# Head of a graph-and-transformer kernel: edge histogram in 40 blocks of ten columns with swapped matmul operands, key maxima one group later, three layers written out instead of looped

## The chip, the cores and the metric

The kernel runs on one core of one Trainium2 chip. The metric is the device time of one execution in microseconds (us); lower is better. PE is TensorE, DVE is VectorE, ACT is ScalarE, POOL is GpSimd, SP is the engine that issues DMAs. PEld is TensorE's weight load.

## The reference, cut to what matters

```python
xn = _layernorm(x, axis=-1)                       # x is 3125 x 256
x = x + _L0_gnn_ref(xn, edge_index, W, b) + _L0_mix_ref(xn[None], ...)[0]
x = x + _L0_ffn_ref(_layernorm(x, axis=-1)[None], ...)[0]

# _L0_gnn_ref: 50000 edges (src, dst) and a loop per node
deg  = jax.ops.segment_sum(ones, dst, num_segments=N)    # the histogram
norm = rsqrt(deg)[src] * rsqrt(deg)[dst]
out  = leaky_relu(segment_sum(norm[:, None] * h[src], dst) + b)

# _L0_mix_ref: 4 layers
for i in range(4):
    h = _layernorm(x, ln1_g[i], ln1_b[i])
    x = x + _linear_attn(h, ...)    # q softmax over the head, k softmax over the nodes
    h = _layernorm(x, ln2_g[i], ln2_b[i])
    x = x + gelu(h @ W1[i] + b1[i]) @ W2[i] + b2[i]
```

`_L0_ffn_ref` is a mixture of 8 experts with one expert a token and a capacity.

## The kernel before, in words

The 3125 nodes are T = 25 tiles of P = 125 rows, in G = 5 groups of TG = 5 tiles. A float operand is kept as two f16 parts, high (made by ACT) and low (made by DVE).

The head does two jobs at once. The first is the degree of each node, a histogram over 400 columns of 128 edges. A node number is split into high part (0 to 24) and low part (0 to 124); for a column, one-hot matrices of both are made (128 x 25 in `OHH`, 128 x 125 in `OHD` or `OHA`) and PE multiplies them into one bank of PSUM, `deg`. In the kernel before there are 20 blocks of HB = 20 columns in HBUF = 3 buffers. DVE's `block` makes 13 one-hots of 125 with one comparison (L1299, 128x1638) and 20 of 25 with another (L1302, 128x520). ACT's `block` makes the other 7: seven squares (L805, 128x125 each) and one Relu over all (L808, 128x875). PE's `block` (L1953) waits for both, and loads the 125-wide one-hot as weights with the 25-wide one moving. Five blocks lie between the statistics of x (`norm_all`: five of L1282, then a block, in turn), the other fifteen are spread over the groups, three each.

The second job is the first layer norm and what needs it. For each group DVE scales five tiles (L1331, `ZN`), PE transposes each (`z1_t`, L1714, into `PT[0]` or `PT[1]` in turn), ACT makes the high part (`z1_hi`, L729) and DVE the low part (`z1_low`, L1074). After the group's three blocks, `km` multiplies the group by the key weights in four steps `u` (L1704: two matmuls of 375 or 250 columns, into two banks in turn) and DVE takes the maximum of each (L1069). In group 1 PE also does the bias products of layer 0 (`biases`, L1670 and on, two of six parts a block). Each engine runs its own list in the order written, and waits on counting semaphores. After the head, PE puts a start maximum into a row (`head`, L1723) and `keys(0)` begins; its third tile waits until DVE has turned `deg` into 1/sqrt (`degrees`).

The four layers are `layer(l)` (`mid`: close the context sums, fold them into the output weights, attention of the first group; then five `body` calls, the middle two of them in an inner loop) and `keys(l + 1)`. DVE, ACT and PE each run the first three in a hardware loop over `l`, the fourth is written behind it. SP's list of weight loads is a loop of its own, POOL's gather is a loop over layers and groups.

At the start POOL fills some thirty constants and then gives `const_done`; ACT's first block and DVE's statistics wait for it.

Of the kernel before, what the change touches and what calls it, by code (L numbers as in the profile page):

```python
# [4 lines left out]
def build(nc, A, out):  # L5
# [3 lines left out]
    ALU = mybir.AluOpType  # L9
# [15 lines left out]
    P = 125  # L25
# [31 lines left out]
    Z1_AT = ((0, 1), (2, 3), (4,))  # L57
    HQ = len(Z1_AT)
    HA = 7
    HD = EI - HA  # L60
    HBUF = 3
# [36 lines left out]
    assert len(QN_AHEAD) + len(QN_AT) == TG and T * P == N and G * TG == T and EI * L * G == EW and CP <= 512  # L98

    ctx = ExitStack()  # L100
    with ctx:
# [109 lines left out]
        HB = EI  # L211
# [6 lines left out]
        C1 = HLB[:, 2 * CHUNK * 2 * D:2 * CHUNK * 2 * D + 2 * KD * 129].bitcast(f32).rearrange("p (k n) -> p k n", k=KD)  # L218
        TH = HLB[0:P, 0:2 * CHUNK * 2 * D].rearrange("p (b j n) -> p b j n", b=2, j=CHUNK)
# [339 lines left out]
        def _(pool):  # L559
# [6 lines left out]

            step(pool.memset(ID[:, :], 0.0))
# [22 lines left out]
            step(pool.memset(ZR[:, :], 0.0))  # L590
# [3 lines left out]
            step(pool.iota(IOTA[:, :], [[1, 128]], base=0, channel_multiplier=0, allow_small_or_imprecise_dtypes=True))  # L594
# [9 lines left out]
            pool.wait_ge(const_done, 1)  # L604
# [97 lines left out]
        def _(act):  # L702
# [175 lines left out]
            with act.Fori(0, L - 1) as l:  # L878
                layer(l)
                keys(l + 1)  # L880
# [74 lines left out]
        def _(dve):  # L955
# [317 lines left out]

            def norm_all(ch, loaded):

                fill(0)
                for t in range(T):
                    if loaded and t % TG == 0:
                        if t:
                            block(t // TG - 1, (t // TG - 1) % HBUF)  # L1280
# [7 lines left out]
                if loaded:  # L1288
                    block(G - 1, (G - 1) % HBUF)
# [36 lines left out]
            ch0.end()  # L1326
            kv_split(0)
# [17 lines left out]
            def degrees():  # L1345
                dve.wait_ge(deg_mm, 1)
# [812 lines left out]
```

## Time and profile before

| | us |
|---|---|
| median of 3 runs | 1666.51 (1664.59 to 1668.48) |
| the profiled execution's own time | 1666.28 |
| its span (first to last instruction) | 1664.3 |
| head, to the first scaled tile | 34.38 |
| head, first scaled tile to the last key maximum | 83.85 |
| last context matmul of one layer to the first of the next body | 21 to 26 |

The page gives busy time of each engine and the chain of work that ended last. The timeline lists instructions in order, each with its start, its time (of a merged run of x instructions: the time from the first's start to the last's end) and the idle time before it. The windows give busy time and the granted TensorE clock (PEclk) in stretches of time; 1.00 is 2.4 GHz, 0.50 is 1.2 GHz.

### The profile page before, as it was taken

To read this page: it belongs to the slowest core of one execution; us is meant where nothing else is said; L and a number is where in the kernel's file an instruction comes from. 1 tells how busy PE (TensorE), PEld (TensorE's weight loads), DVE (VectorE), ACT (ScalarE), POOL (GpSimd) and SP (SyncE) were. 2 spreads that over 40 slices of the span, in tenths; PEclk is the share of its full clock that TensorE was granted. 3 is DMA by queue.
4 is the path that set the end of the run, shared out by engine and by line. 5 is a ranking of instruction groups with operands and counts; after the bars stand their busy time and mean duration, and the time that the engine had idled before them with its cause. 6 is when DMAs were issued, how large, how long until landed. Compare 5 with 4: busy or idle time off the path is not lost.

```text
span 1664.3 us, 36088 instructions
## 1 busy us (share of the span) xinstructions
PE 1431.1 (86%) x11853; PEld 1166.9 (70%) x11853; DVE 1215.2 (73%) x3717; ACT 803.9 (48%) x1817; POOL 672.9 (40%) x816
## 2 busy tenths in 40 slices
PE   4878789999997999999889999997998988389995
PEld 3655567887775887777767787775887877357774
DVE  7457878887686788867678887677777658647774
ACT  6556554444463444545355444465554411166672
POOL 2000354455500444451034444502555513538896
PEclk9959989999997999999989999998999997589998
DMA  5000431122310111121112112300225233265431
GB/s 138 1 26 27 135 122 52 54 63 65 90 52 2 59 56 54 57 68 55 53 34 62 50 51 61 90 11 23 61 62 136 60 46 109 71 196 132 135 104 28
DMA packets 70810, 114.57 MB, mean 69 GB/s; under 512 B 20290, under 2 KB 50822, under 8 KB 70648
## 3 DMA queue, kind: packets, MB, share of 16 engines
q0 software_dynamic: 33936, 68.55, 15.1%
q1 hardware_dynamic: 36712, 43.97, 9.2%
q8 instruction: 89, 1.46, 0.4%
q14 instruction: 73, 0.60, 0.1%
HBM read 97.25 MB, written 17.78 MB: 69 GB/s over the span
## 4 chain that ended last, share of the span: by engine, by line
PE 58%; DVE 21%; ACT 9%; issue 9%; DVEq 1%; POOL 1%; DMA 0%; POOLq 0%; ACTq 0%; SPq 0%
PE PA L1644 23%; PE PH L1644 18%; PE PC L1938 3%; ACT HFB L781 2%; PE PH L1953 1%; DVE ZN L994 1%; ACT HHB L778 1%; PE PT L1714 1%; DVE HLB L1180 1%; DVE HLB L1597 1%; PE PT L1815 1%; PE PT L1794 1%; PE PA L1704 1%; PE PC L1756 1%; ACT HFB L926 1%
## 5 line engine op out<-in xcount | busy, mean ns | idle before, releaser
L640 POOL DMA_INDIRECT GB<-node_table,IB x400 | 395.7, 989 | 91.0 <-issue 72.2
L1644 PE MATMUL PH<-Z2B,W1H 128*128 128x250 f16 (+2 forms) x1536 | 350.0, 316 | 26.9 <-DVE Z2B L1171 16.6
L638 POOL TENSOR_TENSOR PPAD<-PPAD 128x1 f32<-128x1 f32 x200 | 46.8, 234 | 586.9 <-PE PC L1938 577.0
L1644 PE MATMUL PA<-W2H,HHB 128*125 128x256 f16 (+1 forms) x928 | 253.4, 273 | 1.1 <-ACT ZN L938 0.5
L1644 PE MATMUL PA<-W2H,HLB 128*125 128x256 f16 (+1 forms) x928 | 252.9, 273 | 0.0
L1644 PE MATMUL PA<-W2L,HHB 128*125 128x256 f16 (+1 forms) x928 | 252.9, 273 | 0.0
L1644 PE MATMUL PH<-Z2B,W1L 128*128 128x375 f16 (+2 forms) x768 | 242.1, 315 | 0.0
L1644 PEld LDWEIGHTS PH<-Z2B,W1H 128*128 128x128 f16 x1536 | 142.3, 99 | 116.3 <-issue 28.7
L767 ACT ACTIVATE Z2B<-PT 128x250 f16<-128x250 f32 x100 | 34.5, 379 | 365.5 <-PE PT L1815 365.2
L778 ACT ACTIVATE HHB<-PH,B1C 128x375 f16<-128x375 f32 (+1 forms) x320 | 168.0, 525 | 73.3 <-PE PH L1644 72.4
L1180 DVE TENSOR_TENSOR HLB<-HFB,HHB 128x375 f16<-128x375 f32 (+1 forms) x320 | 150.6, 480 | 26.9 <-ACT HFB L781 26.5
L781 ACT ACTIVATE HFB<-PH,B1C 128x375 f32<-128x375 f32 (+1 forms) x320 | 166.3, 520 | 0.2 <-DVE HLB L1180 0.2
L1644 PEld LDWEIGHTS PA<-W2H,HHB 128*125 128x125 f16 (+1 forms) x928 | 126.6, 136 | 4.2 <-DVE HLB L1597 2.5
L1644 PEld LDWEIGHTS PA<-W2L,HHB 128*125 128x125 f16 (+1 forms) x928 | 126.5, 136 | 0.3
L1644 PEld LDWEIGHTS PA<-W2H,HLB 128*125 128x125 f16 (+1 forms) x928 | 126.5, 136 | 0.0
L1186 DVE SCALAR_TENSOR_TENSOR X<-PA,X 125x256 f32<-125x256 f32 (+1 forms) x100 | 41.9, 419 | 98.6 <-PE PA L1644 98.6
L1644 PEld LDWEIGHTS PH<-Z2B,W1L 128*128 128x128 f16 x768 | 76.0, 99 | 40.0 <-issue 4.1
L1938 PE MATMUL PC<-OH,GB 128*128 128x96 f16 x1600 | 101.0, 206 | 2.6 <-DVE RF L1023 2.6
L1938 PEld LDWEIGHTS PC<-OH,GB 128*128 128x128 f16 x1600 | 89.8, 98 | 9.1 <-issue 4.3
L1644 PE MATMUL PA<-KVH,ZB 128*125 128x512 f16 x272 | 93.9, 387 | 0.0
L1597 DVE TENSOR_TENSOR HLB<-HFB,HHB 128x496 f16<-128x496 f32 x64 | 48.2, 770 | 51.7 <-ACT HHB L919 51.1
L1644 PE MATMUL PH<-QOH,ZB 128*125 128x256 f16 x400 | 83.4, 280 | 0.0
(319 smaller groups left out, 3465.1 us busy)
## 6 DMA issues: line engine op xcount, KB each, us to landing
AB<-in_L_ffn_w SPq DMA_DIRECT2D x8, 1024.0 KB, 8.7
ZB<-in_L_ffn_w SPq DMA_DIRECT2D x8, 1024.0 KB, 8.7
GB<-node_table,IB POOLq DMA_INDIRECT x400, 2.8
SW<-in_L_mix_W SPq DMA_DIRECT2D x4, 1024.0 KB, 8.5
HHB<-in_L_mix_W SPq DMA_DIRECT2D x4, 1024.0 KB, 5.6
dispatched<-OH POOLq DMA_DIRECT2D x16, 249.9 KB, 6.0
QTB<-dispatched SPq DMA_DIRECT2D x8, 451.5 KB
X<-in_x SPq DMA_DIRECT2D x5, 560.0 KB
```

The source lines that it names most:

```text
L638: pool.tensor_tensor(PPAD[:, 2 + q:3 + q], PPAD[:, 0:1], PPAD[:, 1:2], ALU.add)
L640: pool.indirect_dma_start(out=GB[:, s, i, :], out_offset=None, in_=TAB, in_offset=bass.IndirectOffsetOnAxis(ap=IB[:, 2 * q + i:2 * q + i + ...
L767: act.activation(Z2H[:, :, j * P:(j + 1) * P], halves(PT[j % 2][:, 0:2 * P]), ACT.Copy).then_inc(t2_hi, 1)
L778: act.activation(HH[:, f, t0 * P:(t0 + tn) * P], PH[u % 2][:, 0:tn * P], ACT.Gelu, scale=1.0 / WS, bias=B1C[:, f:f + 1]).then_inc(hh_done, 1)
L781: act.activation(HF[:, u % RING, 0:tn * P], PH[u % 2][:, 0:tn * P], ACT.Gelu, scale=1.0 / WS, bias=B1C[:, f:f + 1]).then_inc(gelu_done, 1)
L926: act.activation(HE[:, f % 3, :], PH[f % 2][:, 0:CP], ACT.Relu, scale=1.0 / WS, bias=EB1[:, ds(e * NF + f, 1)]).then_inc(er_done, 1)
L994: dve.tensor_scalar(dst, t, MV[:, j, 0:1], NT[:, 0, j:j + 1], ALU.subtract, ALU.mult).then_inc(done, 1)
L1180: dve.tensor_tensor(HL[:, f, cols], HF[:, u % RING, 0:tn * P], HH[:, f, cols], ALU.subtract).then_inc(hl_done, 1)
L1186: dve.scalar_tensor_tensor(tile(g, j), PA[(j + 1) % 2][0:P, 0:D], 1.0 / WS, tile(g, j), ALU.mult, ALU.add).then_inc(x2_done, 1)
L1597: dve.tensor_tensor(HL[:, f, 0:CP], HE[:, f % 3, :], HH[:, f, 0:CP], ALU.subtract).then_inc(ehl_done, 1)
L1644: ins = pe.matmul(o, st(a, c), mv(b, c), start=(start and n == 0), stop=(stop and n == 3 * k - 1), **kw)
L1938: ins = pe.matmul(PC[q // 2 % 2][:, h * W:(h + 1) * W], GB[:, s, i, c:c + 128], OH[:, 2 * q + i, :], start=(h + q % 2 + i + part == 0), st ...
```

## The change

- The histogram is made in 40 blocks of HB = 10 columns in HBUF = 4 buffers: HA = 2 columns on ACT and 8 on DVE in each. Ten blocks (HG = 2 after each group's statistics) come before the groups, then HS = 6 in each group.
- PE loads the 25-wide one-hot as weights and moves the 125-wide one. `deg` becomes 25 x 125; it is copied to SBUF by DVE and transposed back by PE ahead of `head`.
- One transpose follows each of the first five blocks of a group. DVE's `z1_low` comes one block later than it did. `ZN` and `ZN2` are used in turn.
- `km` of a group runs in the next group, one step behind each of its blocks 1 to 4; that of the last group stands at the end. The bias products go to group 2, one part a block.
- POOL makes IOTA and ZR first and gives `const_done` once there and once at the end, as before.
- The loop over the first three layers on DVE, ACT and PE is written out. The inner loop over two groups stays, and so do SP's and POOL's loops.

```diff
-    Z1_AT = ((0, 1), (2, 3), (4,))
-    HQ = len(Z1_AT)
-    HA = 7
-    HD = EI - HA
-    HBUF = 3
+    HB = 10
+    HA = 2
+    HD = HB - HA
+    HBUF = 4
+    HG = EW // (4 * G * HB)
+    HS = 3 * HG
...
+        DEG = C1[0:T, 0, 0:P]
...
+            step(pool.iota(IOTA[:, :], [[1, 128]], base=0, channel_multiplier=0, allow_small_or_imprecise_dtypes=True))
+            step(pool.memset(ZR[:, :], 0.0))
+            pool.sem_inc(const_done, 1)
...
-            for n in range(G):
+            for n in range(G * HG):
                 block(n, n % HBUF)
+            act.wait_ge(const_done, 2)
             kv_split(0)
             for g in range(G):
-                for c in range(HQ):
-                    n = G + g * HQ + c
+                for c in range(HS):
+                    n = G * HG + g * HS + c
                     block(n, n % HBUF)
-                    for j in Z1_AT[c]:
-                        z1_hi(g, g * TG, j)
+                    if c < TG:
+                        z1_hi(g, g * TG, c)
...
-            with act.Fori(0, L - 1) as l:
+            for l in range(L - 1):
                 layer(l)
                 keys(l + 1)
...
+            def blocks(g):
+                for n in range(g * HG, (g + 1) * HG):
+                    block(n, n % HBUF)
...
             for g in range(G):
                 for j in range(TG):
                     t = g * TG + j
-                    dve.tensor_scalar(ZN[:, j, :], X[:, t, :], MV0[:, t, 0:1], HNT[:, 0, T + t:T + t + 1], ALU.subtract,
+                    if g >= 2 and j == 0:
+                        dve.wait_ge(t1_mm, (g - 1) * TG)
+                    dve.tensor_scalar((ZN, ZN2)[g % 2][:, j, :], X[:, t, :], MV0[:, t, 0:1], HNT[:, 0, T + t:T + t + 1], ALU.subtract,
                                       ALU.mult).then_inc(z1_done, 1)
-                for c in range(HQ):
-                    n = G + g * HQ + c
+                for c in range(HS):
+                    n = G * HG + g * HS + c
                     block(n, n % HBUF)
-                    for j in Z1_AT[c]:
-                        z1_low(g, g * TG, j)
-                for u in range(2 * KD):
-                    km(g, g, u)
+                    if c >= 1 and c <= TG:
+                        z1_low(g, g * TG, c - 1)
+                    if g >= 1 and 1 <= c <= 2 * KD:
+                        km(g - 1, g - 1, c - 1)
+            for u in range(2 * KD):
+                km(G - 1, G - 1, u)
...
+            dve.wait_ge(deg_mm, 1)
+            dve.tensor_copy(DEG, PH[0][0:T, 0:P]).then_inc(deg_mm, 1)
             biases(0)
...
-            deg = PH[0][0:P, 0:T]
-            pe.matmul(deg, ZR[:, 0:P], ZR[:, 0:T], start=True, stop=False, skip_group_check=True)
+            deg = PH[0][0:T, 0:P]
+            pe.matmul(deg, ZR[:, 0:T], ZR[:, 0:P], start=True, stop=False, skip_group_check=True)
...
-                    ins = pe.matmul(deg, o, OHH[:, b, i, 0:T], start=False, stop=False, skip_group_check=True)
+                    ins = pe.matmul(deg, OHH[:, b, i, 0:T], o, start=False, stop=False, skip_group_check=True)
...
             for g in range(G):
-                for c in range(HQ):
-                    n = G + g * HQ + c
-                    for j in Z1_AT[c]:
-                        z1_t(g, g * TG, j)
+                for c in range(HS):
+                    n = G * HG + g * HS + c
+                    if c < TG:
+                        z1_t(g, g * TG, c, (ZN, ZN2)[g % 2])
                     block(n, n % HBUF)
-                    for part in range(2 * c, 2 * c + 2) if g == 1 else ():
-                        biases(0, part)
-                for u in range(2 * KD):
-                    km(0, g, g, u)
+                    if g >= 1 and 1 <= c <= 2 * KD:
+                        km(0, g - 1, g - 1, c - 1)
+                    if g == 2:
+                        biases(0, c)
+            for u in range(2 * KD):
+                km(0, G - 1, G - 1, u)
...
                 if first:
+                    pe.wait_ge(deg_mm, 2)
+                    pe.transpose(PH[0][0:P, 128:128 + T], DEG, ID[0:T, 0:T]).then_inc(deg_mm, 1)
                     head(l, 0)
                     head(l, 1)
...
-            with pe.Fori(0, L - 1) as l:
+            for l in range(L - 1):
                 layer(l)
                 keys(l + 1)
```

## Rows read from the trace of the kernel before

**Rows 1.** The page: the chain that ended last, by engine.
```profile
PE 58%; DVE 21%; ACT 9%; issue 9%; DVEq 1%; POOL 1%; DMA 0%; POOLq 0%; ACTq 0%; SPq 0%
```

**Rows 2.** Windows of the head: length, busy of each engine, clock, DMA.
```profile
12.37:34.38 22.01, 11.68 (x101) 11.18 (x101) 20.75 (x82) 16.96 (x46) 1.79 (x1) 1.00 0.53 144
...
49.36:73.22 23.86, 21.11 (x122) 17.93 (x122) 9.04 (x22) 10.77 (x29) 0.00 (x0) 1.00 0.00 1
73.22:88.19 14.97, 11.09 (x78) 8.76 (x78) 9.04 (x21) 10.60 (x29) 0.00 (x0) 0.57 0.00 1
...
103.17:118.23 15.06, 11.45 (x79) 9.26 (x79) 9.12 (x23) 7.70 (x21) 0.00 (x0) 0.50 0.01 2
```

**Rows 3.** Timeline of the start: constants, statistics and first blocks.
```profile
7.51 0.57 DVE L1321 CAST Z2B<-GB 128x800 f16<-128x800 f32 x1
...
12.26 2.14 ACT L805 ACTIVATE HLB<-IOTA,GB 128x125 f16<-128x125 f16 x7 [3.98 <-POOL OH L603]
...
12.37 1.73 DVE L1282 BATCH_NORM_STATS2 CN<-X 125x6 f32<-125x256 f32 x5
...
14.02 0.99 DVE L1299 TENSOR_TENSOR HHB<-IOTA,Z2B 128x1638 f16<-128x1638 f16 x1
14.43 0.94 ACT L808 ACTIVATE HLB<-HLB 128x875 f16<-128x875 f16 x1
14.93 0.42 DVE L1302 TENSOR_TENSOR HLB<-IOTA,Z2B 128x520 f16<-128x520 f16 x1
15.27 2.12 ACT L805 ACTIVATE HLB<-IOTA,GB 128x125 f16<-128x125 f16 x7
```

**Rows 4.** Timeline: key maxima of groups 0 and 1, and the next scaling.
```profile
46.29 1.21 PE L1704 MATMUL PA<-ZB,KVH 128*128 128x375 f16 x4
...
47.12 0.87 DVE L1069 TENSOR_REDUCE KM<-PA 128x1 f32<-128x375 f32 x2 [2.37 <-PE PA L1704]
...
48.57 0.87 DVE L1069 TENSOR_REDUCE KM<-PA 128x1 f32<-128x375 f32 x2 [0.58 <-PE PA L1704]
49.36 1.70 DVE L1331 TENSOR_SCALAR ZN<-X,CN,QTB 125x256 f32<-125x256 f32 x5
...
71.90 0.71 PE L1704 MATMUL PA<-ZB,KVH 128*128 128x375 f16 x4 [0.23 <-DVE KM L1069]
```

**Rows 5.** Timeline of PE: four transposes, and two parts of the bias products.
```profile
39.55 1.07 PE L1714 MATMUL PT<-ID,ZN 125*128 125x125 f32 x4
...
60.90 3.55 PE L1670 MATMUL PC<-VEC,SW 128*128 128x1 f32 x16
```

**Rows 6.** Timeline of PE: 256 columns against 125-wide weights, in a body.
```profile
300.06 0.27 PE L1644 MATMUL PA<-W2L,HHB 128*125 128x256 f16 x1
300.17 0.27 PE L1644 MATMUL PA<-W2H,HLB 128*125 128x256 f16 x1
```

**Rows 7.** Timeline of PE where the layer loop ends: last context, closing matmuls.
```profile
1123.27 0.22 PE L1756 MATMUL PC<-VH,HFB 125*128 125x129 f16 x1
1123.32 0.28 PE L1736 MATMUL PC<-ZR 128*128 128x129 f16 x2
```

**Rows 8.** Timeline of PE from closing matmuls to a layer's first body.
```profile
203.79 0.28 PE L1736 MATMUL PC<-ZR 128*128 128x129 f16 x2
...
226.05 0.81 PE L1644 MATMUL PH<-Z2B,W1H 128*128 128x375 f16 x2 [1.12 <-DVE Z2B L1171]
...
507.43 0.22 PE L1756 MATMUL PC<-VH,HFB 125*128 125x129 f16 x1
...
510.75 0.37 PE L1736 MATMUL PC<-ZR 128*128 128x129 f16 x2 [3.10 <-issue]
...
533.68 0.81 PE L1644 MATMUL PH<-Z2B,W1H 128*128 128x375 f16 x2 [1.13 <-DVE Z2B L1171]
...
815.77 0.22 PE L1756 MATMUL PC<-VH,HFB 125*128 125x129 f16 x1
841.36 0.81 PE L1644 MATMUL PH<-Z2B,W1H 128*128 128x375 f16 x2 [1.13 <-DVE Z2B L1171]
```

More of the change, by code:

```diff
@@ L97, in build @@
     CLEAN_AT = 3
-    assert len(QN_AHEAD) + len(QN_AT) == TG and T * P == N and G * TG == T and EI * L * G == EW and CP <= 512
+    assert HS >= TG + 1 > 2 * KD and EW == 4 * G * HG * HB and len(QN_AHEAD) + len(QN_AT) == TG and T * P == N and G * TG == T and EI * L * G == EW and CP <= 512
     ctx = ExitStack()
@@ L589, in _ @@
             step(pool.memset(GBR[:, :], 0.0))
-            step(pool.memset(ZR[:, :], 0.0))
             step(pool.memset(PPAD[:, :], 0.0))
@@ L603, in _ @@
             pool.memset(OH[:, :, :], 0.0).then_inc(const_done, 1)
-            pool.wait_ge(const_done, 1)
+            pool.wait_ge(const_done, 2)
             pool.wait_ge(neg_done, 2)
@@ L1279, in norm_all @@
                         if t:
-                            block(t // TG - 1, (t // TG - 1) % HBUF)
+                            blocks(t // TG - 1)
                         dve.wait_ge(loaded[t // TG], 32)
@@ L1288, in norm_all @@
                 if loaded:
-                    block(G - 1, (G - 1) % HBUF)
+                    blocks(G - 1)
                     dve.tensor_scalar(VR[:, 0, :], MV0[:, :, 1], EPS, None, ALU.add)
@@ L1326, in _ @@
             ch0.end()
+            dve.wait_ge(const_done, 2)
             kv_split(0)
@@ L1345, in degrees @@
             def degrees():
-                dve.wait_ge(deg_mm, 1)
+                dve.wait_ge(deg_mm, 3)
                 cd = Chain(dve, d_head, 0, NEWTON + 1, after=LN + 1)
-                newton(cd, PH[0][0:P, 0:T], 1.0, DNT, DNI)
+                newton(cd, PH[0][0:P, 128:128 + T], 1.0, DNT, DNI)
                 dve.tensor_scalar(DO[:, :], DNT[:, 0, :], 1.0 / TS, None, ALU.mult)
@@ L1465, in layer @@
                 body(l, G - 1, l * G + G - 1, final, last=True, ahead=False)
-            with dve.Fori(0, L - 1) as l:
+            for l in range(L - 1):
                 layer(l)
@@ L1706, in km, with z1_t @@
                 ins.then_inc(km_mm, 1)
-            def z1_t(g, n0, j):
+            def z1_t(g, n0, j, z=ZN):
                 n = n0 + j
@@ L1713, in z1_t @@
                 for h in range(KD):
-                    ins = pe.transpose(PT[j % 2][:, h * P:(h + 1) * P], ZN[:, j, h * 128:(h + 1) * 128], ID[0:P, 0:P])
+                    ins = pe.transpose(PT[j % 2][:, h * P:(h + 1) * P], z[:, j, h * 128:(h + 1) * 128], ID[0:P, 0:P])
                 ins.then_inc(t1_mm, 1)
@@ L1952, in block @@
                     o = OHD[:, b, i, 0:P] if i < HD else OHA[:, b, i - HD, :]
-                    ins = pe.matmul(deg, o, OHH[:, b, i, 0:T], start=False, stop=False, skip_group_check=True)
+                    ins = pe.matmul(deg, OHH[:, b, i, 0:T], o, start=False, stop=False, skip_group_check=True)
                 ins.then_inc(hist_mm, 1)
-            for n in range(G):
+            for n in range(G * HG):
                 block(n, n % HBUF)
+            pe.wait_ge(const_done, 2)
             for g in range(G):
-                for c in range(HQ):
-                    n = G + g * HQ + c
-                    for j in Z1_AT[c]:
-                        z1_t(g, g * TG, j)
+                for c in range(HS):
+                    n = G * HG + g * HS + c
+                    if c < TG:
+                        z1_t(g, g * TG, c, (ZN, ZN2)[g % 2])
                     block(n, n % HBUF)
-                    for part in range(2 * c, 2 * c + 2) if g == 1 else ():
-                        biases(0, part)
-                for u in range(2 * KD):
-                    km(0, g, g, u)
-            pe.matmul(deg, ZR[:, 0:P], ZR[:, 0:T], start=False, stop=True, skip_group_check=True).then_inc(deg_mm, 1)
+                    if g >= 1 and 1 <= c <= 2 * KD:
[4 more added lines that the diff above has]
+                km(0, G - 1, G - 1, u)
+            pe.matmul(deg, ZR[:, 0:T], ZR[:, 0:P], start=False, stop=True, skip_group_check=True).then_inc(deg_mm, 1)
             def own(t):
@@ L1991, in keys @@
                     if first and t == 2:
-                        pe.wait_ge(deg_mm, 2)
+                        pe.wait_ge(deg_mm, 4)
                     kv(l, t, t % 2)
@@ L2050, in _ @@
             keys(0, first=True)
-            with pe.Fori(0, L - 1) as l:
+            for l in range(L - 1):
                 layer(l)
```

2 lines of the change are left out of this document (removed).

## The prediction, on record before the result

> **What bounds the kernel now.** I read the page's chain first: PE is 58% of it, DVE 21%, and 9% is time in which an engine waited for nothing that the profile shows [rows 1]. The change touches two places, so I read the windows of the head, then its timeline, then PE's timeline at each passage from one layer to the next.
>
> In the head no engine is full: a group without bias products takes 15.0 us, in which PE is busy 11.1, ACT 10.6 and DVE 9.0 [rows 2]. The group with them takes 23.86, with PE at 21.1 [rows 2]. So it is the order of waits that sets the head, not a busy share. The start is bound by DVE: 20.75 of 22.01 us [rows 2], and it begins late, since DVE was through with the edges at 8.08 and its statistics begin at 12.37, behind POOL's last constant [rows 3].
>
> At the layers, PE stands still after the last context matmul: 507.43, then nothing until 510.75, with "issue" as the cause [rows 8]. Where the loop ends instead, the same two instructions are 0.05 us apart [rows 7]. So the idle time belongs to the jump back.
>
> **The start.** DVE's statistics begin at 8.1 instead of 12.37: gain 4.3. What it needs is x: DMA moved 208 GB/s in the first 12.37 us [rows 2], 1.7 MB by 8.1 us, which is more than the edges and the first of five parts of x (0.65 MB each). Each of DVE's comparisons takes, from start to next start, 0.91 us for 1638 elements and 0.34 for 520 [rows 3]: 0.51 ns an element and 0.075 fixed. The new ones, 8 x 126 = 1008 and 10 x 26 = 260, then take 0.59 and 0.21: 0.80 a block, against 1.25 for twice the columns. Ten new blocks in this stretch are 8.0 against 6.25, loss 1.7. ACT's block was 3.01 [rows 3]; with two squares (0.29 more for the second, 0.39 for the first, both from seven in 2.14) and a Relu of 250 columns instead of 875 (0.94; I take 0.4) it is 1.1, under DVE's pace. The first scaled tile comes at 34.38 - 4.3 + 1.7 = 31.8.
>
> **PE's block.** No row has 25-wide f16 weights, nor 125 columns moving against them. At the full clock 129 columns took 0.05 us from start to start [rows 7], so 125 columns take about 0.055 there and 0.104 at the lower clock. Whether the weight load hides: a load of 125 columns beside 256 moving ones was spaced 0.11 us [rows 6], so even a load five times as wide was hidden under the matmul. Bounds: 0.055 (full clock), 0.22 (lower clock, a full-width load in the open). I take 0.104 a column of edges, 1.04 a block, since the clock of the head is the lower one: four key matmuls took 1.21 us at 46.29 but 0.71 at 71.90 [rows 4]; the windows print 1.00 in the first but the spacing (0.31 a 375 columns) is that of 1.2 GHz, and from 75 us on they print 0.50 [rows 2].
>
> **Group 0.** No key maxima in it now. PE needs 0.47 for a tile's two transposes (four in 1.07, of which 0.94 is spacing [rows 5]) and 1.04 for the block: 1.5 a step; ACT 1.1 + 0.36; DVE 0.80 + 0.35. PE sets it. Scaling 1.63, first block 0.93 until PE can start, then block 0 (1.04), three steps of 1.5, the fifth tile's transposes (0.47), its high and low part (1.0): 9.6 us, against 15.0. The next group's scaling runs beside PE's last block.
>
> **Groups 1, 3 and 4.** Here the key maxima lie in steps 1 to 4, and this makes a ring. DVE's list is block c, low part, maximum c-1, block c+1. PE's is transpose c, block c, key matmuls c-1. DVE's maximum therefore waits for PE's block c, which waits for DVE's block c; the next block on DVE is queued behind the maximum. So the four buffers give no overlap in these steps. One turn: DVE block to its second comparison's end 0.87, handover 0.06, PE block 1.06, key matmuls to the start of the maximum 0.83 for 375 columns (46.29 to 47.12 [rows 4]) and 0.62 for 250, maximum 0.46 or 0.33: 3.28 and 2.94, mean 3.11. The low part (0.35), the transposes (0.47) and ACT's 1.5 lie beside these. The group: scaling 1.63, step 0 with step 1 4.8 (PE does block 0, a transpose and block 1 in a row), steps 2 to 4 9.2, step 5 and the last low part 1.15: 16.8 us, against 15.0. The maxima that stood alone before, 46.29 to 49.36 [rows 4], are gone from the group's end, but the ring costs more. Three groups: loss 5.4.
>
> **Group 2** has the bias products, 1.77 us a part (16 of 32 small matmuls in 3.55 [rows 5]; the last two parts taken as equal). PE's step is 0.47 + 1.04 + 0.52 + 1.77 = 3.8, more than the ring, so PE sets it: 5.4 to the end of part 0, four steps 15.2, 1.1 in which the next group waits for parts 4 and 5: 21.7, against 23.86. Gain 2.2.
>
> **End of the head.** The last group's maxima stay open, 3.15 us, plus 0.75 for PE's block ahead of them. Sum from the first scaled tile: 9.6 + 3 x 16.8 + 21.7 + 3.9 = 85.6, against 83.85. The copy of `deg` on DVE adds 0.25 ahead of `head`; PE's transpose back lies beside DVE's small operations. So the head ends at 31.8 + 85.6 + 0.25 = 117.65, against 118.23: gain 0.6.
>
> **The layers written out.** From the last context matmul to the next body's first: 26.25 us (507.43 to 533.68) and 25.59 (815.77 to 841.36) behind the jumps; from the closing matmuls of layer 0, with no jump ahead and the same work behind, 22.26 (203.79 to 226.05) [rows 8], plus 0.05. Gain 3.9 + 3.3 = 7.2. It is more than the two idle times of 3.1, because PE comes out of the pause at the lower clock. DVE and ACT jump at the same moment, in the cover of PE's pause; all three loops are written out, so none is left to wait for. The bound below is nothing (if the fetch of instructions stalls elsewhere), the bound above 7.2 and the waits computed in registers, which become constants: those lie beside PE's matmuls, at most 0.5. SP's loop stays, and its loads are far ahead.
>
> **Sum.** The profiled execution took 1666.3, 0.2 under the median. 1666.3 - 0.6 - 7.2 = **1658.5 us**.
>
> **The rivals.**
>
> *The clock rises in the head.* The new blocks move five times the columns. PE came to the full clock at 71.9 after a stretch of matmuls without a gap, and fell back by 75 (the mean of 0.57 over 73.22 to 88.19 is 2.1 us at 1.00) [rows 2, 4]. Group 0 is now such a stretch: PE sets its pace for about 8 us. If the clock rises there and stays through the coupled groups, the ring is 0.87 + 0.06 + 0.55 + 0.46 + 0.40 = 2.3 instead of 3.1: 16 steps by 0.8 is 12.5, with the small rest 14, and the time 1644. If it lasts for one group, 3 less: 1655. Against it: it fell back at 75 behind the start of a group, where PE has little to do but transposes, and each group keeps such a start. What decides too is whether transposes count, for they are a third of group 0's PE time. The Trainium skill, "TensorE: Matmul & The Clock Gate", Part 4, says that a transpose does not count as PE-busy in the same way; by that the clock stays low in group 0 and this rival falls. No row here has transposes alone before a rise. I give 0.08 to the whole and 0.17 to a part.
>
> *The ring is slower than worked out, and the kernel slower than before.* If the weight load lies in the open, each pair is up to 0.22 us and a block 2.2: 1.1 more in each of 16 ring steps, about 8 more in groups 0 and 2 and the blocks outside the ring, 26 in all: 1684. It decides against the change from 0.5 more a ring step on (8 us, all that is gained). Against it stand the hidden loads [rows 6]. Chance 0.05.
>
> *Writing out saves nothing,* because the stall is moved: longer code, fetched in one line, could stall inside a layer. Then 1665.7, no change. Against it: the fourth layer is such code already and passes its start in 0.05 us [rows 7]. Chance 0.05.
>
> **Numbers.** As forecast 0.63 (1655.5 to 1662, since an error of 0.15 us in the ring is 2.4 us, and the phase at which the clock rises in `keys(0)` is worth one or two). Clock in part 0.17 (1652 to 1657), in whole 0.08 (1644), slower 0.05, nothing saved 0.05, other 0.02. The range that leaves out no more than two in ten: 1649 to 1664. Within 0.2% (3.3 us) is about what cannot be told from no change: faster 0.87, same 0.07, slower 0.06.
>
> **What would show it right or wrong.** Right: statistics from about 8.1; first scaled tile near 31.8; group 0 near 10 us and groups 1, 3 and 4 near 16.8, with DVE's idle time in them ended by the key matmuls of PE; last maximum near 117; PE with no issue idle time between the last context and the closing matmuls at all passages, and 22.3 us from there to the body. Wrong: ring steps of 2.3 (clock at 1.00), or of over 3.6; an idle time of 3 us with "issue" anywhere in the layers; x arriving later than DVE wants it.

## The result, and the profile after

The changed kernel takes 1653.88 us (median of 3 runs, 1652.88 to 1653.96) against 1666.51: a ratio of 0.9922, 95% interval 0.99 to 0.9945. Forecast were 1658.5 us and a range of 1649 to 1664. The profiled execution took 1652.88 us with a span of 1651.1, so 13.2 us less than the span before.

The 13.2 us stand in these places, each read from PE's timeline at the first matmul of a body, the last context matmul and the like (minus is faster):

| stretch | before | after | difference |
|---|---|---|---|
| start to first scaled tile | 34.38 | 32.03 | -2.35 |
| first scaled tile to the end of the last maximum | 83.85 | 83.89 | 0.0 |
| from there to the first body | 107.82 | 106.36 | -1.5 |
| layer 0, first body to last context | 281.38 | 281.63 | +0.25 |
| passage to layer 1 | 26.25 | 21.43 | -4.8 |
| layer 1, first body to last context | 282.09 | 283.85 | +1.8 |
| passage to layer 2 | 25.59 | 21.43 | -4.2 |
| layer 2, first body to last context | 281.91 | 280.53 | -1.4 |
| passage to layer 3 | 20.61 | 20.62 | 0.0 |
| layer 3 and the end | 520.42 | 519.33 | -1.1 |

These are two single executions. The experiments below hold four more profiles with the same new head (two of them with 28 short instructions added in VectorE's idle time). In after and these four the last maximum ends at 115.92, 114.94 (e2_head_only), 112.84 (e3_inner_dve), 113.39 (e5_head_pad) and 115.26 (e9_after_pad), and the first body begins at 221.8 to 224.1. So a difference of a microsecond or two within the head is within what one and the same head shows.

The chain of the page, by engine, has "issue" at 7% where [rows 1] had 9%; PE stays at the top.

```profile
PE 57%; DVE 25%; ACT 8%; issue 7%; DVEq 1%; POOL 1%; DMA 1%; POOLq 0%; ACTq 0%; SPq 0%
```

The start of VectorE's statistics, against [rows 3]: at 7.81 and not 12.37, directly behind its last work on the edges, and with comparisons of half the columns.

```profile
7.01 0.76 DVE L1328 CAST Z2B<-GB 128x800 f16<-128x800 f32 x1
7.81 0.42 DVE L1289 BATCH_NORM_STATS2 CN<-X 125x6 f32<-125x256 f32 x1
8.15 1.39 DVE L1289 BATCH_NORM_STATS2 CN<-X 125x6 f32<-125x256 f32 x4
9.46 0.66 DVE L1306 TENSOR_TENSOR HHB<-IOTA,Z2B 128x1008 f16<-128x1008 f16 x1
10.04 0.28 DVE L1309 TENSOR_TENSOR HLB<-IOTA,Z2B 128x260 f16<-128x260 f16 x1
```

The windows of the head, one for the start and one for each group of five tiles (first the window and its length, then PE, PEld, DVE, ACT, POOL, the granted clock, DMA share and GB/s), answer to [rows 2]:

```profile
8.15:32.03 23.88, 11.39 (x100) 10.06 (x100) 22.57 (x91) 11.85 (x34) 5.70 (x13) 1.00 0.69 176
32.03:42.06 10.03, 7.87 (x60) 5.65 (x60) 8.38 (x23) 6.31 (x20) 0.00 (x0) 1.00 0.00 1
42.06:57.14 15.08, 9.20 (x85) 6.16 (x83) 9.96 (x28) 9.32 (x28) 0.00 (x0) 0.79 0.00 1
57.14:77.96 20.82, 19.92 (x119) 16.59 (x118) 9.95 (x27) 7.81 (x23) 0.00 (x0) 0.50 0.00 1
77.96:94.34 16.38, 11.26 (x86) 6.90 (x86) 10.05 (x27) 7.69 (x23) 0.00 (x0) 0.71 0.00 0
94.34:115.92 21.58, 15.96 (x97) 9.93 (x95) 11.78 (x32) 6.81 (x20) 0.00 (x0) 0.51 0.00 1
```

Group 0, which has no key maxima now, has become 5 us shorter than a group before; groups 1 and 3 are about as long or longer, although DVE and PE are busy for 9 to 11 of their 15 to 16 us. What fills the rest is seen in VectorE's timeline of group 4. The bracket is the idle time ahead of an instruction and what ended it; these are the rows that answer to the maxima in [rows 4]:

```profile
100.66 0.55 DVE L1072 TENSOR_REDUCE KM<-PA 128x1 f32<-128x375 f32 x1 [2.70 <-PE PA L1718]
101.12 0.67 DVE L1306 TENSOR_TENSOR HHB<-IOTA,Z2B 128x1008 f16<-128x1008 f16 x1
101.71 0.29 DVE L1309 TENSOR_TENSOR HLB<-IOTA,Z2B 128x260 f16<-128x260 f16 x1
101.92 0.42 DVE L1077 TENSOR_TENSOR ZB<-PT,ZB 128x250 f16<-128x250 f32 x1
103.86 0.42 DVE L1072 TENSOR_REDUCE KM<-PA 128x1 f32<-128x250 f32 x1 [1.52 <-PE PA L1718]
...
107.13 0.55 DVE L1072 TENSOR_REDUCE KM<-PA 128x1 f32<-128x375 f32 x1 [1.74 <-PE PA L1718]
```

Each maximum waits for the key matmul of PE behind the block that VectorE has just made, and the next block's comparison is queued behind the maximum. PE's timeline of the same steps shows the other half: its block waits for the comparison that VectorE could make only after the maximum. The two wait for each other in a ring.

```profile
102.06 1.02 PE L1967 MATMUL PH<-HHB,HLB 128*25 128x125 f16 x8 [1.02 <-DVE HLB L1309]
102.87 0.41 PE L1967 MATMUL PH<-HLB 128*25 128x125 f16 x2
103.22 0.60 PE L1718 MATMUL PA<-ZB,KVH 128*128 128x250 f16 x2
```

From maximum to maximum it is 3.20 and 3.27 us, 6.47 for a pair.

The passage from layer 0 to layer 1 (from the last context matmul to the next body) on PE, against [rows 8]: no idle time is left between the last context matmul and the closing ones, 0.06 us apart.

```profile
503.91 0.22 PE L1770 MATMUL PC<-VH,HFB 125*128 125x129 f16 x1
503.97 0.28 PE L1750 MATMUL PC<-ZR 128*128 128x129 f16 x2
```

The first body of layer 1 starts at 525.34.

And one thing that was not there before: in layer 1 a body takes 51.44 us from its first matmul to the next body's (620.17 to 671.61), where the body at its place takes 47.5 and 47.4 in layers 0 and 2. VectorE's timeline in it:

```profile
619.61 0.40 DVE L1174 TENSOR_TENSOR Z2B<-PT,Z2B 128x250 f16<-128x250 f32 x1
620.23 0.36 DVE L1275 TENSOR_TENSOR AB<-PC,AB 128x192 f32 x1 [0.22 <-issue]
623.94 0.06 DVE L983 MEMSET PAD<- 125x1 f32 x1 [3.35 <-issue]
```

It stands still for 3.35 us with "issue" as the cause. Between the last two rows lies the jump back of VectorE's inner loop over the middle bodies (`with dve.Fori(1, G - 2) as g`), which the change left alone. Before the change the same instruction comes 0.27 us late:

```profile
321.41 0.36 DVE L1272 TENSOR_TENSOR AB<-PC,AB 128x192 f32 x1 [0.35 <-issue]
322.03 0.06 DVE L980 MEMSET PAD<- 125x1 f32 x1 [0.27 <-issue]
```

### The profile page after: what moved, and what is told of

Its sections match the earlier page's. It is cut to its first block, busy times and chain, and to the rows that moved or that the text cites. A ratio compares the mean times of both kernels' runs of the same rounds, so it can differ in the third digit from the quotient of the medians.

```text
span 1651.1 us, 34412 instructions
## 1 busy us (share of the span) xinstructions
PE 1425.1 (86%) x11854; PEld 1153.5 (70%) x11854; DVE 1221.9 (74%) x3758; ACT 784.2 (47%) x1777; POOL 673.7 (41%) x816
## 4 chain that ended last, share of the span: by engine, by line
PE 57%; DVE 25%; ACT 8%; issue 7%; DVEq 1%; POOL 1%; DMA 1%; POOLq 0%; ACTq 0%; SPq 0%
PE PA L1658 23%; PE PH L1658 17%; PE PC L1952 3%; DVE ZN L997 2%; DVE HLB L1183 2%; PE PH L1967 2%; ACT HFB L783 2%; DVE HLB L1611 1%; PE PA L1718 1%; ACT HHB L780 1%; PE PT L1728 1%; PE PT L1829 1%; PE PT L1808 1%; PE PC L1770 1%; ACT HFB L929 1%
```

## The experiments

Ratios are to the kernel before, run on the same chip beside each (its medians there: 1667.6, 1667.2 and 1667.5 us), with 95% intervals. The kernel after has 0.9922 [0.99, 0.9945]. A run's ratio is told from it only when the two are some 0.0027 apart, which is 4.5 us (worked out from the two intervals); below that, only the traces can decide. Traces are of one execution each.

**The two halves, one at a time.** First, only the three outer loops written out, with the old head:

```
-            with dve.Fori(0, L - 1) as l:
+            for l in range(L - 1):
```

> The kernel before with only the layer loops of DVE, ACT and PE written out; the head is the old one. Theory A (each jump back costs what lies from the last context matmul to the next body, and waits become constants): 26.25 and 25.59 us there become 21.4, that is 9.0, and the three passes of last body and keys lose 0.8 each, 2.4 in all: 11.4, time 1655. If DVE's jump in an inner loop stalls once for 3.3 us as it does in the changed kernel, about 4 less: 1659. Rival B (only PE's two idle times of 3.1 go): 1660 with the constants' share nil. Rival C (the head made the gain): 1666.

Measured: 1657.82 us, 0.994 [0.9927, 0.9954]. This is theory A with its one stall (1659). Both passages take 21.4 us, the idle time before the closing matmuls is gone, and in layer 0 VectorE stands still once, for 3.63 us, in a body of 52.57.

Then the new head alone, with the loops as before, on ScalarE, VectorE and TensorE:

```
-            for l in range(L - 1):
+            with dve.Fori(0, L - 1) as l:
```

> The changed kernel with the three layer loops put back; the head is the new one. Theory A: the head's 2.4 us and 1.4 us more up to the first body are all that is left: 1662.7, with idle times of 3.1 us before the closing matmuls again, and about 22.3 us less than nothing changed in the passages (26 us each). Rival C (the head made the gain): 1654.

Measured: 1681.93 us, 1.0084 [1.0071, 1.0098]: 14 us slower than before, where up to the first body the new head gains 1.9 us in this trace and 3.8 in that of after. The two halves give -0.6% and +0.84% and both together -0.78%, so they don't add, and something that depends on both is at work. The trace names it: three bodies of 53.85, 54.23 and 54.08 us, one in each looped layer, where the kernel before has 47.5. VectorE in the first:

```profile
319.52 0.36 DVE L1275 TENSOR_TENSOR AB<-PC,AB 128x192 f32 x1 [0.18 <-issue]
323.24 0.06 DVE L983 MEMSET PAD<- 125x1 f32 x1 [3.36 <-issue]
...
325.44 0.18 DVE L992 BATCH_NORM_AGGREGATE MV<-ST 125x2 f32<-125x6 f32 x1 [1.21 <-issue]
```

PE then waits 5.78 us for the statistics that come behind:

```profile
328.65 0.68 PE L1728 MATMUL PT<-ID,ZN 125*128 125x125 f32 x2 [5.78 <-DVE ZN L997]
```

The last of VectorE's rows above is a further idle time with "issue" as the cause, of 1.2 to 1.4 us in all three bodies; no other run has one of that size there. The three bodies are 6.3 to 6.7 us too long, 19.7 together. The profiled execution was the slowest of five (1685.73 us), with a span 19.6 us longer than before: -1.9 to the first body, 19.7 in the three bodies, 1.8 in the rest.

**Is it the inner loop?** The kernel after with VectorE's inner loop written out too:

```
-                with dve.Fori(1, G - 2) as g:
+                for g in range(1, G - 2):
```

> The changed kernel with DVE's inner loop over two groups written out too; ACT and PE keep theirs. Theory A (the 3.35 us of DVE at 620.6 in the trace, which make that body 51.44 us instead of 47.4, are DVE's jump back to code that is no longer at hand): no such idle time in any layer, all middle bodies 47.2 to 47.5, about 4 us less: 1650. Rival D (the stall is a fetch of long straight code and no jump): an idle time of about 3 us remains somewhere on DVE, 1654.

Measured: 1641.38 us, 0.9845 [0.9831, 0.9858], 13 us below after where the stall explains 4. No stall is left, and in addition each middle body takes 46.5 us instead of 47.5, which is 6 us in the three layers of two such bodies. Of the remaining 3 us, 1.15 lie in layer 0's first body and 1.6 in three bodies of the fourth layer. VectorE's recorded register operations fell from 556 to none (ALU_OP) and from 499 to 201 (FUSED_REGOPS). Where the 1.0 us of a middle body lies is seen in VectorE's waits in layer 0's first one (270.94 to 318.46 in after, then 269.70 to 316.21 here); no jump stands in that stretch:

```profile
DVE AB L1275 <- issue: 1.2, 4, 0.5
```

```profile
DVE AB L1275 <- issue: 0.2, 1, 0.2
```

The columns are the total, the number of times and the longest. The idle time ahead of the instructions that write `AB`, behind register operations in the loop, fell from 1.2 to 0.2 us.

**What decides whether the stall comes: the place of the code.** With e2_head_only 41 more of VectorE's recorded instructions (waits and register operations with them) come ahead of the jump than before. Counted so, each loop passed once, the stalls stand at 1118 (e2_head_only, in all three layers), 1998 (after, layer 1) and 982 (e1_loops_only, layer 0), and there is none at 1077, 1023, 2973, 1957 and 2932. Two kernels shift nothing but that place. The head alone, with 28 memsets of one column put in where VectorE waits for PE:

```
+                        if g == G - 1:
+                            for i in range(7 * c, 7 * c + 7):
+                                dve.memset(PAD[:, 2 * TG - 3 + i:2 * TG - 2 + i], 0.0)
                         km(g - 1, g - 1, c - 1)
```

> The kernel e2_head_only (new head, the layers' loops kept) with 28 memsets of one column added to VectorE's instructions. They stand in the last group of the head, where VectorE waits 1.5 to 2.7 us for TensorE in every step, so their own 28 x 0.06 = 1.7 us should be hidden. They move VectorE's code of the layers on by 28 instructions. Theory: the 1.0% that e2_head_only lost is three stalls of VectorE at the jump back of its inner loop over the middle bodies, and these depend on where the code lies alone. Counted in recorded instructions, the jump stands at 1077 in the kernel before (no stall), 1118 in e2_head_only (a stall in each of three layers), 982, 1957 and 2932 in e1_loops_only (stall, none, none) and 1023, 1998 and 2973 in the kernel after (none, stall, 0.23 us). Modulo 128 the stalls are at 78, 86 and 94 and the rest at 29, 37, 53, 116 and 127. At 1118 + 28 = 1146 (122 modulo 128) there should be none: the head's gain of 3.8 us is left and the ratio to the kernel before is 0.998, middle bodies 47.5 us. Rival: the stalls come from what the new head does to the layers (a buffer, a semaphore, the clock), then they stay and the ratio is 1.008 as before.

Measured: 1664.05 us, 0.9985 [0.9975, 0.9994], 16.5 us faster than e2_head_only by the ratios, by adding 28 instructions. VectorE at the jump, in the three layers alike:

```profile
317.40 0.36 DVE L1275 TENSOR_TENSOR AB<-PC,AB 128x192 f32 x1 [0.35 <-issue]
318.01 0.06 DVE L983 MEMSET PAD<- 125x1 f32 x1 [0.26 <-issue]
```

And the kernel before, wholly unchanged but for 32 such memsets in its idle time ahead of the constants:

```
+            for i in range(32):
+                dve.memset(PAD[:, 2 * TG + 4 + i:2 * TG + 5 + i], 0.0)
             dve.wait_ge(const_done, 1)
```

> The kernel before with 32 memsets of one column ahead of VectorE's wait for the constants, in its idle time from 8.1 to 12.4 us (32 x 0.06 = 1.9 us, hidden). Nothing else is changed. Theory of the code's place: the jump back of VectorE's inner loop moves from 1077 to 1109 (85 modulo 128, between the stalled ones at 78 and 94), so each of the three looped layers gets a stall of some 3.3 us at that jump and a middle body of 54 us in place of 47.5: 3 x 6.5 = 19.6 us, a ratio of 1.012. Rival: no stall without the new head, ratio 1.000.

Measured: 1682.56 us, 1.0095 [1.0082, 1.0109], 15 us slower: a stall in each of the three layers, as forecast, and far from the rival's 1.000. Its stalled bodies take 52.28, 52.32 and 53.03 us, a little less than the 54 expected.

```profile
320.86 0.36 DVE L1272 TENSOR_TENSOR AB<-PC,AB 128x192 f32 x1
324.76 0.06 DVE L980 MEMSET PAD<- 125x1 f32 x1 [3.55 <-issue]
```

Last, the kernel after with the same 28 memsets as e5_head_pad:

```
+                                dve.memset(PAD[:, 2 * TG - 3 + i:2 * TG - 2 + i], 0.0)
```

> The kernel after with the 28 memsets of e5_head_pad at the same place. Nothing else is changed. By the places in recorded instructions the jumps back of VectorE's inner loops come to 1051, 2026 and 3001, which is 27, 106 and 57 modulo 128, all outside the stalled places seen (78 to 94). Theory: the middle body of layer 1 that took 51.4 us takes 47.5, the kernel is 4 us faster than after, a ratio to the kernel before of 0.990 (0.9922 for after). Rival: the slow body of layer 1 is of another cause and stays, ratio 0.992.

Measured: 1648.9 us, 0.9894 [0.9877, 0.9911], 4.7 us below after by the ratios. The body of layer 1 takes 47.36 us in place of 51.44. So the rule of the place held in three kernels that were forecast by it: stalls at 78, 84, 86 and 94 modulo 128 (the remainder after division by 128), none at 27, 29, 37, 53, 57, 106, 116, 122 and 127 (in e6_pad_before the place counted out is 1108, one less than forecast). The runs that follow bear it out. In e4_max_late, e8_max_tail and e10_start_late the jump of layer 1 stands at 1998 as in after, in e11_swap_back at 1997 (77), and each has the stall there, of 3.42 to 3.51 us, and no other. So these compare fairly with after. The count is of recorded instructions, not of addresses, so the modulus is only what fits; modulo 256 parts the two kinds as well. That the place decides is shown; how the chip fetches is not, from these runs alone. The Trainium skill, "Runtime: NRT & Kernel Launch", "Instruction fetch mechanics", says that prefetch is sequential over two 16 KiB pages and that a taken branch to a target outside of them has to fetch it first. This agrees with a jump back behind which VectorE is idle for 0.2 to 0.3 us in one place and 3.3 to 3.6 in another.

**The ring.** If the maximum waits because it is read only one block late, then one block later should free it:

```
-                    if g >= 1 and 1 <= c <= 2 * KD:
-                        km(g - 1, g - 1, c - 1)
+                    if g >= 1 and 2 <= c <= 2 * KD + 1:
+                        km(g - 1, g - 1, c - 2)
```

(on VectorE alone; PE makes the product where it did and gets waits on `km_read` where it would overtake the reader.)

> The changed kernel with DVE's key maximum one step later (after block c+1 in place of after block c), and four waits on PE that this needs. Theory A (in steps 1 to 4 DVE and PE wait for each other in a ring of 2.9 to 3.3 us): with DVE one block ahead PE sets the step, 0.47 + 1.04 + 0.52 = 2.1 us at the lower clock, or ACT with 1.5 at the full one; groups 1, 3 and 4 go from 15.1 and 16.4 to about 12.3, group 2 with its bias products hardly changes: about 11 less, 1643. Rival E (something else in the list, such as the high part on ACT, holds the step at 3): 1653.

Measured: 1635.79 us, 0.9806 [0.978, 0.9832], 19 us below after by the ratios. The windows of its groups 1 to 4, in which the clock is also high for much of the time:

```profile
42.00:51.72 9.72, 7.66 (x88) 5.44 (x85) 9.68 (x28) 8.72 (x27) 0.00 (x0) 1.00 0.01 2
51.72:69.39 17.67, 16.02 (x113) 13.25 (x110) 10.34 (x28) 8.03 (x25) 0.00 (x0) 0.64 0.00 1
69.39:81.69 12.30, 10.81 (x93) 7.32 (x93) 9.85 (x27) 7.37 (x23) 0.00 (x0) 0.82 0.00 0
81.69:95.76 14.07, 10.50 (x96) 6.96 (x93) 11.61 (x32) 7.32 (x22) 0.00 (x0) 0.88 0.01 1
```

In group 1 VectorE is busy for 9.68 of 9.72 us: it has become the bound, and its maxima follow one another in 1.5 to 1.6 us without idle time; at the same full clock a ring step of after takes 2.49. The same instructions, with one order changed, give 9.72 us where after takes 15.08. The head ends 20 us earlier, more than the 11 expected of the ring. The windows print a higher clock in groups 2, 3 and 4 (0.64, 0.82 and 0.88 where after has 0.50, 0.71 and 0.51), and PE is busy for 79% of group 1 and 88% of group 3, where it was 61% and 69%. How much of the 20 us is the clock's, no run separates.

The other way out of the ring is the order of before, the four maxima together at their group's end (on VectorE, and so on PE):

```
-                    if g >= 1 and 1 <= c <= 2 * KD:
-                        km(g - 1, g - 1, c - 1)
-            for u in range(2 * KD):
-                km(G - 1, G - 1, u)
+                for u in range(2 * KD):
+                    km(g, g, u)
```

> The kernel after with the key maxima of a group at that group's end again, as in the kernel before; blocks of ten, the rest of the new head and the written out layers stay. Theory: in groups 1, 3 and 4 of the kernel after (15.1, 16.4 and 21.6 us) the maximum between two blocks closes a ring (VectorE's comparisons, TensorE's block and key matmul, VectorE's maximum) of 2.5 us a step at the full clock and 3.2 at the low one. With the maxima together at the end a group is the 10.0 us of group 0 and four maxima of about 1 us, 14 us, group 2 some 5 us more for the biases: the head ends at 32 + 5 x 14 + 5 = 107 us in place of 115.9, the ratio is 0.9865 (1645 us). Rival: the maxima and their matmuls cost the same wherever they stand, so that the head ends at 114 or later and the ratio is 0.991 or more.

Measured: 1649.84 us, 0.9893 [0.9879, 0.9908]. The windows of the five groups:

```profile
32.24:46.14 13.90, 9.86 (x78) 6.50 (x78) 10.14 (x28) 7.89 (x24) 0.00 (x0) 1.00 0.00 1
46.14:60.76 14.62, 11.20 (x78) 7.09 (x78) 9.96 (x28) 7.74 (x23) 0.00 (x0) 0.65 0.00 1
60.76:85.51 24.75, 21.80 (x122) 16.58 (x122) 10.13 (x28) 7.81 (x23) 0.00 (x0) 0.59 0.00 1
85.51:98.88 13.37, 8.84 (x78) 5.95 (x78) 10.13 (x27) 7.69 (x23) 0.00 (x0) 0.87 0.01 1
98.88:112.46 13.58, 9.11 (x79) 6.02 (x79) 10.22 (x28) 6.69 (x20) 0.00 (x0) 0.87 0.00 0
```

Four groups are at the 14 us that the theory gave, but the one with the bias products takes 24.75 and not 19: six parts of 1.77 us on top of 14 would make 24.6, so they seem to lie beside nothing here. The head ends at 112.5: it was to be 107, and the rival's 114 isn't reached either. By the ratios it is 4.8 us below after, and the two intervals overlap a little. From the first scaled tile to the last maximum it takes 80.2 us, where the five profiles with the ring and the same start have 80.9 to 83.9. So out of the ring by one step later is clearly faster; out of it by the old order is likely faster, and that moving the maxima between the blocks was by itself a loss in this change is likely, not shown.

**The start.** ScalarE and VectorE wait for all constants again:

```
-            dve.wait_ge(const_done, 1)
+            dve.wait_ge(const_done, 2)
```

> The kernel after, but ScalarE and VectorE wait at their start for all of GpSimd's constants, as in the kernel before, in place of the first two. Theory: the statistics start at 12.4 us in place of 8.15 and everything up to the last maximum moves with them, so the kernel loses 4.3 us against after, a ratio of 0.995. Rival: what follows (the ring of the groups, the clock) takes the start up in part, a loss of under 2 us, ratio 0.9935 or less.

Measured: 1655.68 us, 0.9938 [0.9922, 0.9953], 2.7 us above after by the ratios, which is not told from nothing. The trace: the statistics begin at 12.47, the first tile is scaled at 36.20 instead of 32.03 (4.2 later), the last maximum ends at 119.19 instead of 115.92 (3.3) and the first body begins at 224.59 instead of 222.28 (2.3). The 4.2 us at the start are shown. How much of them lasts is not: with the early start and the same head e9_after_pad takes 83.1 us for its groups, as this kernel does, against 83.9 in after, and its first body begins at 223.40, 1.2 before this one. What shrinks the loss behind the head goes with the clock. From the last maximum to the first body the windows print a mean clock of 0.95 here and the stretch takes 105.4 us; in after it is 0.93 and 106.4, in the kernel before 0.91 and 107.8, in e3_inner_dve 0.89 and 109.35. In e11_swap_back it is 0.95 and 107.5, so the clock is not all of it. So at the first body an early start of 4.2 us was worth 2.3 against after and 1.2 against e9_after_pad.

**The operands.** The histogram's one-hots change sides back:

```
-                    ins = pe.matmul(deg, OHH[:, b, i, 0:T], o, start=False, stop=False, skip_group_check=True)
+                    ins = pe.matmul(deg, o, OHH[:, b, i, 0:T], start=False, stop=False, skip_group_check=True)
```

> The kernel after with the histogram's operands as in the kernel before: the one-hot of 125 columns is loaded as weights and the one of 25 streams, the sum lies in PSUM as 125 x 25, and the copy, the transpose and one wait of the swapped version fall away. Theory: at the low clock ten weight loads of 125 columns bind TensorE as ten streams of 125 do (1.14 us by the row of the kernel before against 1.16 to 1.23 for ten), so the ring keeps its 3.2 us a step, and the end gains the copy and the transpose, 0.5 us at most: ratio 0.992, as after. Rival: it is the stream of 125 columns that lets the clock rise at 40.6 and 81.5 us; without it the clock stays low through the head, the steps at 2.5 us become 3.2, group 0 and the ends of groups 1 and 3 lose 3 to 5 us in all, ratio 0.994 to 0.995.

Measured: 1657.41 us, 0.9941 [0.9927, 0.9954], 3.2 us above after by the ratios. This is the rival's ratio, but the intervals overlap, and the time alone doesn't decide. Its PE timeline in group 1 (printed clock 1.00) and, below it, that of after at the same step:

```profile
46.02 1.00 PE L1965 MATMUL PH<-HLB,HHB 128*125 128x25 f16 x8
46.86 0.37 PE L1965 MATMUL PH<-HLB 128*125 128x25 f16 x2
47.08 0.79 PE L1716 MATMUL PA<-ZB,KVH 128*128 128x375 f16 x2
```

```profile
45.64 0.63 PE L1967 MATMUL PH<-HHB,HLB 128*25 128x125 f16 x8
46.10 0.27 PE L1967 MATMUL PH<-HLB 128*25 128x125 f16 x2
46.31 0.49 PE L1718 MATMUL PA<-ZB,KVH 128*128 128x375 f16 x2
```

Two key matmuls take 0.79 us here and 0.49 there: with 25 columns streaming PE is still at 1.2 GHz, whatever the window prints, and with 125 it is at 2.4. At the lower clock the old way is even the faster one (ten in 1.06 from the first to the next row's start, 1.16 in after), and its ring steps are 3.10 and 3.18 against 3.20 and 3.27. What the swap brings is the clock in parts of groups 0, 1 and 3. The five groups take 9.9, 16.8, 19.6, 17.8 and 20.8 us in e11_swap_back and 10.0, 15.1, 20.8, 16.4 and 21.6 in after: the swap gains 3.1 in groups 1 and 3, loses 2.0 in groups 2 and 4 and does nothing for group 0. So the rival's mechanism is there, but in the head it is worth 1.0 us net and not 3 to 5.

**Both improvements together.** e4_max_late with the inner loops of the three engines written out:

```
-                with pe.Fori(1, G - 2) as g:
+                for g in range(1, G - 2):
```

> The kernel e4_max_late (key maxima read one block later still) with the inner loops over the middle bodies written out on ScalarE, VectorE and TensorE. Theory: the two gains lie in different places and add: 0.9806 of e4_max_late less the 12.5 us that e3_inner_dve gained over the kernel after (the 4 us stall in layer 1, and 1.0 us in each of six middle bodies with no register computed on VectorE), so a ratio of 0.973 (some 1622 us), or 1 to 2 us less where the registers of TensorE or ScalarE cost anything. Rival: a long code without jumps is itself fetched more slowly or the clock gives some of it back, ratio 0.977 or more.

Measured: 1623.32 us, 0.9736 [0.9721, 0.9751], the fastest of all and 2.6% under the kernel before. The gains added.

## Why the prediction was right, and where it was not

The time was 4.6 us below the forecast, inside the range, and below the bounds that stood for the likeliest case alone (1655.5 to 1662). It lies where the rival of a clock that rises in part of the head was put (1652 to 1657), and the clock did rise there: 3.2 of the 5.4 us beyond the forecast gain lie in and behind the head. By its steps:

- **The start**: statistics from 7.81 (8.1 forecast), first scaled tile at 32.03 (31.8). Both close to what was worked out. x was there in time. The 208 GB/s of the forecast stand in this window of the kernel before:

```profile
0.00:12.37 12.37, 0.00 (x1) 0.03 (x1) 4.44 (x10) 1.40 (x2) 9.56 (x33) 1.00 0.90 208
```

- **PE's block**: 1.16 us from its first matmul to the next row at the lower clock, where 1.04 was taken; 0.104 us from one matmul to the next, so the load is hidden, as taken.
- **Group 0**: 10.03 (9.6). **Group 2**: 20.82 (21.7). Within a microsecond. In group 0 a step took 1.76 us at the lower clock where 1.5 was worked out, and the rise of the clock in its last steps took part of that back.
- **Groups 1, 3 and 4**: the ring was there with the mechanism as described, and its pair of steps took 6.47 us at the lower clock against 6.22 worked out, most of it PE's block. Forecast were 16.8 us each; measured 15.08 and 16.38, and 4 with the last maxima 21.58 against 16.8 + 3.9 = 20.7. The term that was mis-sized is the clock, which I held at its lower level. It rose in group 0, at 40.5 us, behind the unbroken stretch of PE's blocks and transposes, and again in group 3, and ring steps of 2.49 us (46.84 to 49.33) stand where 2.3 was worked out for that case. This is the rival "the clock rises in part", to which I gave 0.17 and 1655 us. e11_swap_back shows it from the other side: at the lower clock its group 1 takes 16.8 us, the forecast's figure, though with the old operands, whose steps are a little shorter.
- **Do transposes count for the clock?** The Trainium skill, "TensorE: Matmul & The Clock Gate", Part 4, says that a transpose does not count as PE-busy in the same way, and was cited against the rise. PE came to the full clock in group 0 of after, with the transposes taking a third of its time there (0.60 of 1.76 us a step); in e11_swap_back, where the same transposes stand beside narrower streams, it did not. Transposes then did not hinder a rise, and they did not suffice for one either. That they did not suffice agrees with the page; that the clock can't rise with them in between does not follow.
- **End of the head**: the last maximum ends at 115.92 (forecast 117.65 with the copy of `deg`, which here begins at 115.84), so the gain is 2.3 and not 0.6. The other profiles with this head have up to 3.1 us less, so this is one draw. 1.5 more appear by the first body; they were no term of my sum, though the prediction says that the phase of the clock in `keys(0)` is worth one or two. They go with it: the mean clock of that stretch was 0.93, and 0.91 before.
- **The layers written out**: 9.0 us in two passages against 7.2. The idle time of 3.1 is gone as forecast, but my base line of 22.3, from layer 0, was too long: the later passages take 21.43. In `keys` with `first=True` the transposes `q_t` stand at the very end, where the later ones have them among the tiles; that this is the 0.9 us is argued, not shown. Term mis-sized by 1.8.
- **Constants for registers**: taken as 0, at most 0.5. From a layer's fifth body to its last context 95.49 became 94.70 in layer 0, and 0.8 in the other two as well: 2.4 us in all. It goes with the outer loops, though not always by so much: 94.7 to 95.1 in e1_loops_only, where they are written out with the old head, 95.4 to 95.5 in e2_head_only, where they are kept with the new one. In VectorE's inner loop the cost is 1.0 us a body, and there it is idle time with "issue" as the cause (e3_inner_dve). This step failed: the registers don't lie beside PE's matmuls, they hold up VectorE's own queue.
- **"Nothing saved", the stall that moves**: I named "an idle time of 3 us with issue anywhere in the layers" as a sign of being wrong, and there it was, 3.35 us at 620 us, 3.9 to 4.1 us in the body's length. I looked for it in the straight code, and priced it at all that is gained. It sits in a loop that the change didn't touch, and it costs a third of the 13.2 us. The reason given against it (straight code passes in 0.05 us) was true and beside the point: straight code did not stall in any run, but all that follows an edit lies elsewhere. How many of the three looped layers it hit was luck: one here, none with 28 more instructions (e9_after_pad), and all three with the same head and the outer loops kept (e2_head_only), which made that kernel slower than before. The prediction has no price for that.

The sum of what was measured: 2.3 and 1.5 in the head and behind it, 9.0 in the passages and 2.4 for constants, less 4.1 for the stall, is 11.1 of the 13.2 us between the two spans. The remaining 2.1 lie in single bodies that differ by 0.3 to 1.5 us either way; 1.1 of them in layer 3, whose code is as before; no run here splits them further. Against the forecast's own 7.8 these are 1.7 and 1.5 in and behind the head, 1.8 in the passages, 2.4 for constants and the 2.1 of single bodies, less the stall of 4.1. The stall (+4.1) and what I had too small in the layers (-4.2) hid each other, so the total looks better than its steps.

## What to carry to other kernels

Before an engine's short operation is moved between two long ones, write down each engine's list of a step and see whether the operation's own producer is queued behind what the engine makes just ahead of it. One step later or all at the end, the same instructions took 9.7 and 14.6 us in group 1 where the ring took 15.1, though at another clock each; at the full clock alone a step was 1.6 us against 2.5. And a change that adds or removes instructions ahead of a hardware loop can turn a stall of 3.3 us a jump on or off: look at the "issue" idle time behind every jump before a gain or a loss of 1% is put down to the edit itself. Where the code is short enough, write the loop out; its registers cost on VectorE even where the jump is cheap.

## What the runs showed of the hardware beyond that

- 28 or 32 memsets of 0.06 us each moved the time by 15 to 17 us (e5_head_pad, e6_pad_before), with nothing else changed.
- One stall of 3.35 us on VectorE made a body 4 to 6.7 us longer, the more the longer the clock was low behind it: for 3.4 us of the 51.44 us body of after, for 6.8 of the 52.57 us body of e1_loops_only, for 6.8 to 10.3 of e2_head_only's bodies, which also have the second idle time of 1.2 to 1.4 us. PE was idle for 4.7 to 6.2 us each time, 5.78 in the row above.
- The clock printed by the windows is 1.00 until the first recorded change. In e11_swap_back it is printed so from 32 to 122 us, where two key matmuls take the 0.79 us of the lower clock. The duration of a known shape is the better witness.
- VectorE's statistics, comparisons and maxima kept their times (1.39 for four, 0.67, 0.29, 0.55 us) in every kernel that has the new head and at either clock of TensorE, but for one comparison at 19.1 to 19.3 us, beside GpSimd's PARTITION_ALL_REDUCE, that took 1.02 to 1.22 in eight of ten.
